# A graph network on one core: one branch for the program, a longer pass tail, and a reordered setup

## What was changed

In the setup: the test for equal keys in earlier columns works on 16-bit integers (keys times a mask, then one comparison), its sum is no longer taken by VectorE but added by TensorE to the folded rank sums, and the fold width goes from 24 to 12; one product is cut in two halves, each with its own signal; the mending of the previous pair's left-overs moves behind the products; SyncE stores the previous pair's weights and left-overs ahead of this pair's grid, and ScalarE copies the weights last. The tile number column is replaced by a slice of a row of bounds. In the passes: a pass's tail holds the next pass's steps 4 and 5 in place of step 4, the selectors for them, and the first load of messages; one wait for the last rows is dropped on TensorE's steps. The flag is tested once, around all nine passes.

```diff
-FOLD = 24
+FOLD = 12
     def done_early(p):
-        return EARLY + 1 if 0 < p < P_SAGE else 0
+        return EARLY + 2 if 0 < p < P_SAGE else 0
...
     # SyncE, setup: windows(i, u, known)
-            store_grid(q)
             if not (known and q == 0):
+                store_weights(q - 1)
                 store_left(q - 1)
                 if not (known and q == 1):
                     sp.wait_ge(lo_used, q - 1)
                     sp.sem_inc(sp_ran, 1)
                 load_back(q - 1)
+            store_grid(q)
...
     # SyncE, a pass's end
             store_rows(At(p, NT - 3))
-            store_rows(At(p, NT - 2))
-            if p < P_GCN:
+            if more:
+                sp.wait_ge(pair_summed, early_step(p + 1, 0).pairs())
+                load_oh(early_step(p + 1, 2))
                 sp.wait_ge(tile_summed, NT * p + CREDIT_T + 6 * CHUNK)
                 sp.wait_ge(sum_taken, NT * p + 6 * CHUNK)
                 reload(p, 5)
+            store_rows(At(p, NT - 2))
+            if more:
+                sp.wait_ge(pair_summed, early_step(p + 1, 1).pairs())
+                load_oh(early_step(p + 1, 3))
             store_rows(At(p, NT - 1))
-            if p < P_GCN:
+            if more:
+                load_msgs(At(p + 1, 0), 0)
                 sp.wait_ge(tile_summed, NT * (p + 1) + CREDIT_T)
                 sp.wait_ge(sum_taken, NT * (p + 1))
                 reload(p, 6)
...
     # TensorE, setup: place_pair(q, first)
             parts = NCLS // FOLD
+            for t, pieces in ((0, ((0, WC),)), (1, ((0, WC // 2), (WC // 2, WC)))):
+                by_column = folds[t][:, 0:WC * FOLD].rearrange("p (n c) -> p n c", c=FOLD)
+                for piece, (lo, hi) in enumerate(pieces):
+                    pe.wait_ge(sums_picked[t], q * len(pieces) + piece + 1)
+                    for a in range(parts):
+                        mm(by_column[:, lo:hi, :], eye_bf[:, :], prods[t][:, lo:hi, a * FOLD:(a + 1) * FOLD],
+                           start=a == 0 and piece == 0, stop=False)
+            pe.wait_ge(same_made, q + 1)
             for t in range(2):
-                pe.wait_ge(sums_picked[t], q + 1)
-                for a in range(parts):
-                    last = mm(folds[t][:, 0:WC * FOLD], eye_bf[:, :], prods[t][:, :, a * FOLD:(a + 1) * FOLD],
-                              start=a == 0, stop=a == parts - 1)
-                last.then_inc(rank_folded[t], 1)
+                by_column = folds[t][:, 0:WC * FOLD].rearrange("p (n c) -> p n c", c=FOLD)
+                mm(by_column, eye_bf[:, :], same[:, t, :, 0:FOLD], start=False, stop=False)
+                mm(by_column[:, :, 0:WC - FOLD], eye_bf[:, :], same[:, t, :, FOLD:WC], start=False, stop=True
+                   ).then_inc(rank_folded[t], 1)
...
     # TensorE, passes: in the steps ahead, `if a < 7` is now `if a < G_TILES`; a pass's end
+            end = At(p, NT - 1)
+            turn_sums(end)
+            if p < P_GCN:
+                pe.wait_ge(rows_loaded[EARLY], 16 * (p + 1))
+                oct_(early_step(p + 1, 0), 0)
+            first_product(end)
+            if p < P_GCN:
+                oct_(early_step(p + 1, 0), 1)
+            second_product(end)
+            if p < P_GCN:
+                pe.wait_ge(rows_loaded[EARLY + 1], 16 * (p + 1))
+                for m in range(OCTS):
+                    oct_(early_step(p + 1, 1), m)
+        with pe.If(full < 1):
+            for p in range(NPASS):
+                one_pass(p, False)
+        with pe.If(0 < full):
+            for p in range(NPASS):
+                one_pass(p, True)
...
     # ScalarE, setup: copy_slots(q, first); the weight copies stood beside the grid copies
+            if not first:
+                act.wait_ge(weights_stored, q * 96)
+                act.sem_inc(act_ran, 1)
+            for t in range(2):
+                a_(weight_out[t][0:GM].rearrange("p (k i b) -> p k i b", k=K, b=SB),
+                   ps_agg[t][0:GM, 512:512 + NCLS].rearrange("p (i k b) -> p k i b", k=K, b=SB), ACT.Copy,
+                   scale=room_all[0:GM, ds(q * 2 + t, 1)]).then_inc(weight_copied, 1)
...
     # ScalarE, a pass's end
             copy_turned(end)
+            if p < P_GCN:
+                copy_pair(early_step(p + 1, 0), 0)
             after_first(end)
...
             if p < P_GCN:
-                copy_pair(more, 1)
-                move_out(more)
+                copy_pair(early_step(p + 1, 1), 0)
             high(end)
+            if p < P_GCN:
+                copy_pair(early_step(p + 1, 1), 1)
+                move_out(early_step(p + 1, 1))
             middle(end)
...
     # VectorE, setup: rank_pair
-            if not first:
-                mend_left(q - 1)
                 for t in range(2):
                     dve.wait_ge(left_placed[t], q)
                 dve.sem_inc(dve_ran, 1)
-            rank_in_lower(0)
-            rank_in_lower(1)
-            v.tensor_tensor(same, key.rearrange("p t (n o) -> p t n o", o=1).to_broadcast([P, 2, WC, WC]),
-                            key.rearrange("p t (o n) -> p t o n", o=1).to_broadcast([P, 2, WC, WC]), ALU.is_equal)
-            dve.drain()
-            v.tensor_tensor(same, same, earlier.to_broadcast([P, 2, WC, WC]), ALU.mult)
-            dve.drain()
-            v.tensor_reduce(out=ahead, in_=same, axis=AX.X, op=ALU.add)
+            rank_in_lower(0, 0, WC)
+            rank_in_lower(1, 0, WC // 2)
+            rank_in_lower(1, WC // 2, WC)
+            v.tensor_tensor(same_keys, key_flat.rearrange("p t (o n) -> p t o n", o=1).to_broadcast([P, 2, WC, WC]),
+                            earlier.to_broadcast([P, 2, WC, WC]), ALU.mult)
+            dve.drain()
+            v.tensor_tensor(same.rearrange("p t n (h o) -> p (t n) h o", o=2),
+                            same_keys.rearrange("p t n (h o) -> p (t n) h o", o=2),
+                            key_i.rearrange("p t (n h) o -> p (t n) h o", h=1).to_broadcast([P, 2 * WC, WC // 2, 2]),
+                            ALU.is_equal).then_inc(same_made, 1)
+            if not first:
+                mend_left(q - 1)
             if spare_work is not None:
                 spare_work()
...
-            v.tensor_tensor(rank, rank, ahead, ALU.add)
-            dve.drain()
...
-            v.tensor_scalar(tile_col[:, :], tile_col[:, :], 2.0, None, ALU.add)
             dve.drain()
```

More of the change, by code:

```diff
@@ L171, in build @@
     key_i, lane_i = [c.take(4 * WC, i16).rearrange("p (t n o) -> p t n o", t=2, o=2) for _ in range(2)]
+    key_flat = c.take(2 * WC, i16).rearrange("p (t n) -> p t n", t=2)
+    same_keys = c.take(2 * WC * WC, i16).rearrange("p (t n m) -> p t n m", t=2, m=WC)
     same = c.take(2 * WC * WC, bf16).rearrange("p (t n m) -> p t n m", t=2, m=WC)
-    earlier = c.take(WC * WC, bf16).rearrange("p (o n m) -> p o n m", o=1, m=WC)
-    here, key, rank, ahead, left, left_sum, spare_pos, batch, own, placed, own_here = [
-        c.take(2 * WC, fp32).rearrange("p (t n) -> p t n", t=2) for _ in range(11)]
+    here, key, rank, left, left_sum, spare_pos, batch, own, placed, own_here = [
+        c.take(2 * WC, fp32).rearrange("p (t n) -> p t n", t=2) for _ in range(10)]
     own_type = c.take(2 * WC * K, fp32).rearrange("p (t n k) -> p t n k", t=2, k=K)
@@ L190, in build @@
     row_total = c.take(4, bf16)
-    span_f = c.take(NT, fp32)[0:1, :]
     left_base = c.take(2, fp32)
@@ L197, in build @@
     lo_two = c.take(2 * TILE_SLOTS, bf16)
+    earlier = c.take(WC * WC, i16).rearrange("p (o n m) -> p o n m", o=1, m=WC)
     lane_hot = [prod[:, a * WC * P:(a + 1) * WC * P].rearrange("p (n c) -> p n c", c=P) for a in range(2)]
@@ L205, in build @@
     n_tmp = sb("n_tmp", [P, NT], fp32)
-    tile_col = sb("tile_col", [P, 2], fp32)
     place_row = sb("place_row", [P, SLOTS], fp32)
@@ L298, in build @@
     std = sb("std", [P, NT], fp32)
+    span_f = std[0:1, :]
     rstd = sb("rstd", [P, 1], fp32)
@@ L341, in build @@
     sums_picked = [sem(f"sums_picked{i}") for i in range(2)]
+    same_made = sem("same_made")
     rank_folded = [sem(f"rank_folded{i}") for i in range(2)]
@@ L383, in build @@
     raw_written = [sem(f"raw_written{i}") for i in range(2)]
+    weight_copied = sem("weight_copied")
     weights_stored = sem("weights_stored")
@@ L573, in done_early, with early_step @@
     def done_early(p):
-        return EARLY + 1 if 0 < p < P_SAGE else 0
+        return EARLY + 2 if 0 < p < P_SAGE else 0
+    def early_step(p, n):
+        return Step(GSTEPS * p + EARLY + n)
     def next_chunk(at):
@@ L666, in store_grid, with store_weights @@
             sp.dma_start(two_tiles(q).rearrange("(t r) c -> r t c", t=2), grid_out[0:GM]).then_inc(grid_stored, 16)
+        def store_weights(q):
+            sp.wait_ge(weight_copied, q * 2 + 2)
+            sp.sem_inc(sp_ran, 1)
             for t in range(2):
@@ L727, in _ @@
             windows(7, u, True)
+        store_weights(WPAIRS - 1)
         store_left(WPAIRS - 1)
@@ L831, in one_pass @@
```

(76 more changed lines are left out.)

## What the kernel has to compute

```python
x = _layernorm(x + gated_network(x, ...))   # 4 steps: typed messages, segment sum, GRU cell
x = _layernorm(x + isomorphism_net(x, ...)) # 2 layers: segment_sum(x[src], dst), then an MLP
x = _layernorm(x + convolution(x, ...))     # degree-normalized segment sum, relu, batchnorm
x = _layernorm(x + weighted_mean(x, ...))   # segment_sum(x[src] * edge_weight, dst) / degree
# every layer's core:
msgs = feat[src]
agg = jax.ops.segment_sum(msgs, dst, num_segments=12500)
```

## Baseline

| | |
|---|---|
| median of 3 runs (lowest to highest) | 8242.77 us (8235.85 to 8251.61) |
| the profiled execution: its time / its span | 8249.7 us / 8247.9 us |
| VectorE busy | 6741.0 us, 82% |
| TensorE busy | 6295.5 us, 76% |
| GpSimd busy | 5075.7 us, 62% |
| ScalarE busy | 3801.6 us, 46% |
| granted TensorE clock, mean | 0.911 |

### One profiled run, no edit

One profiled execution on the slowest core, in us unless ns is written; L12 is line 12 of the kernel. 1 busy time (PEld: TensorE's weight loads), 2 busy tenths in 40 slices (PEclk: granted clock), 3 DMA queues, 4 the chain that ended last, 5 costly groups with the idle time before them and its releaser, 6 DMA issues.

```text
span 8247.9 us, 313730 instructions
## 1 busy us (share of the span) xinstructions
PE 6295.5 (76%) x128525; PEld 5416.9 (66%) x128526; DVE 6741.0 (82%) x12922; ACT 3801.6 (46%) x11010; POOL 5075.7 (62%) x4208
## 2 busy tenths in 40 slices
PE   3676767758988887888777778866668878874887
PEld 2333333358887887888777767766667777763777
DVE  8988888858887897888789967767768977776888
ACT  1444454545444554555677743321124432224665
POOL 2454544536655665666455568867777768875665
PEclk7889988889999999999999988888889988887999
DMA  3211111258888888888777788888988888874887
GB/s 93 77 58 53 59 53 54 65 151 213 209 215 218 220 219 217 215 216 227 197 187 188 197 225 238 237 236 239 237 245 231 235 239 235 232 201 139 221 216 187
DMA packets 1129626, 1524.78 MB, mean 185 GB/s; under 512 B 377756, under 2 KB 822525, under 8 KB 1125296
## 3 DMA queue, kind: packets, MB, share of 16 engines
q1 hardware_dynamic: 888528, 874.46, 40.6%
q10 hardware_dynamic: 126656, 456.61, 16.6%
q0 software_dynamic: 113056, 174.29, 11.8%
HBM read 965.84 MB, written 538.99 MB: 182 GB/s over the span
## 4 chain that ended last, share of the span: by engine, by line
DVE 43%; PE 19%; DMA 15%; DVEq 8%; issue 8%; ACT 3%; POOL 2%; SPq 2%; ACTq 0%; POOLq 0%
DVE work L1983 8%; DMA work<-bounce_f 8%; DVE work L1978 6%; PE ps_agg L1168 6%; DVE work L1948 5%; DMA bounce_f<-work 4%; PE ps_pair L1155 4%; DVE work L1962 3%; DVE work L1770 2%; POOL work L975 2%; DVEq L1787 2%; DVEq L1982 2%; DVE work L1762 1%; PE ps_gate L1063 1%; PE ps_agg L1190 1%
## 5 line engine op out<-in xcount | busy, mean ns | idle before, releaser
L975 POOL DMA_INDIRECT work<-node_rows,work x3528 | 4234.6, 1200 | 2055.7 <-issue 1252.2
L1168 PE MATMUL ps_agg<-work 120*128 120x64 bf16 x42336 | 1590.7, 198 | 733.2 <-DVE work L1983 690.4
L1168 PEld LDWEIGHTS ps_agg<-work 120*128 120x128 bf16 x42336 | 1497.7, 101 | 807.7 <-issue 797.5
L1155 PE MATMUL ps_pair<-rows_now,work 128*128 128x64 bf16 x44064 | 1718.3, 199 | 272.4 <-DMA work<-src_onehots 157.2
L1155 PEld LDWEIGHTS ps_pair<-rows_now,work 128*128 128x128 fp8e4 x44064 | 1603.0, 102 | 300.8 <-issue 286.4
L1978 DVE TENSOR_TENSOR work<-work 120x1024 f32<-120x1024 f32 x882 | 1077.4, 1222 | 524.6 <-DMA work<-bounce_f 516.4
L1423 ACT ACTIVATE work<-ps_pair 120x512 f32<-120x512 f32 x1632 | 954.0, 585 | 810.4 <-PE ps_pair L1155 627.0
L1190 PE MATMUL ps_agg<-work 128*128 128x64 bf16 x27048 | 1059.8, 195 | 116.0 <-DMA work<-node_rows,work 61.4
L1983 DVE TENSOR_TENSOR work<-work 120x1024 f32<-120x1024 f32 x882 | 1080.9, 1226 | 80.9 <-issue 2.1
L1948 DVE TENSOR_TENSOR work<-iota_bf,dl_all 120x2048 bf16<-120x2048 bf16 x882 | 1075.4, 1219 | 51.9 <-issue 20.6
L1190 PEld LDWEIGHTS ps_agg<-work 128*128 128x128 bf16 x27048 | 959.9, 99 | 208.4 <-issue 116.4
(11 more groups left out here) (342 smaller groups left out, 9955.0 us busy)
## 6 DMA issues: line engine op xcount, KB each, us to landing
bounce_f<-work ACTq DMA_DIRECT2D x918, 480.0 KB
work<-bounce_f SPq DMA_DIRECT2D x882, 480.0 KB
work<-src_onehots SPq DMA_DIRECT2D x918, 256.0 KB
work<-node_rows,work POOLq DMA_INDIRECT x3528
hs<-grid_vals SPq DMA_DIRECT2D x49, 960.0 KB, 4.9
node_rows<-stage SPq DMA_DIRECT2D x686, 48.0 KB
rows_now<-node_rows SPq DMA_DIRECT2D x42, 768.0 KB, 8.0
src_onehots<-work SPq DMA_DIRECT2D x17, 1536.0 KB, 8.5
```

What stands on the lines that cost most here:

```text
L975: pool.indirect_dma_start(out=ring[:, at.slot6() * LB + b, 0:3 * H], out_offset=None, in_=table_of(at.p), in_offset=bass.IndirectOffsetOnA ...
L1155: last = mm(to[:, a * H:(a + 1) * H], oh[s.buf()][:, EIGHT * m + a, :], rows_now[:, s.chunk() * CHUNK + EIGHT * m + a, x * H:(x + 1) * H], ...
L1168: last = mm(acc[:, to:to + H], hot, tops(thirds[at.two()])[0:ROWS, x, b, :], start=x == 0 and (b == 0 or p < P_GIN1 and b == GB // 2), sto ...
```

## A guess before measuring

VectorE's chain was taken to pace the setup, and the first messages' DRAM round trip to hold each next pass. 1.95 us times 49 pairs (about 95 us), 35 us and 10 us sum to 140 us: 8103 us, range 8035 to 8170 us.

## Measured

Change in run time: -0.47%.

The changed kernel took 8205.07 us (median of 5, 8186.45 to 8208.23) beside 8242.77 us of before (median of 5). The ratio is 0.9953, with a 95% interval of 0.9932 to 0.9973: faster by about 38 us, where 140 us were forecast. The profiled execution, 8186.45 us (span 8184.3 us), was the fastest of the five, so the two spans differ by more than the medians.

What follows compares the result with a forecast made beforehand.

Steps and rivals of the forecast that it cites:

- The instructions that VectorE saves in a pair: Setup pair: 0.45 us from shorter folded reductions and the dropped addition, 0.2 us net for the dropped tile counter.
- the shorter reductions and the dropped addition: Setup pair, VectorE: two shorter folded reductions and one addition dropped, together about 0.45 us a pair.
- the tile counter: Setup pair: dropping the tile counter, set against the added copy, gains 0.2 us net.
- the 16-bit comparison and the dropped sum: Setup pair: VectorE's 0.82 us comparison and 0.83 us sum, not counted as gain because TensorE's gate fold ended last.
- The wait ahead of the mended records: Setup pair, VectorE: of a 1.53 us wait, 1.3 us gained by the earlier left-over store and later mending.
- The pass ends: Between passes: first messages' DRAM round trip starts about 6 us sooner, taken as 5 us at seven ends, 35 us.
- the branches left out: Passes: leaving out the repeated branches takes away perhaps 10 us more.
- The way to a slower time: Setup: weight stores and copies ahead of the rank copy, more fold pieces; 4 us a pair, about 8395 us; slower 0.05.

Runs made afterwards that it cites:

- the setup part alone: The change's setup hunks only, with passes, tails and branches as before, against the kernel before: 8209.6 us beside 8242.27 us, ratio 0.9957.
- the pass part alone: The change's pass hunks only (early steps, earlier loads, one branch), setup as before, against the kernel before: 8222.75 us beside 8242.27 us, ratio 0.9979.

## Review

### Why the prediction was too large

The forecast was 140 us faster: 95 us in the setup, 45 us in the passes. The change brought 38 us (8205.07 beside 8242.77 us, ratio 0.9953, 0.9932 to 0.9973). The direction was right and the size was not. In the profiles the setup gave 31 us; the setup part alone made the kernel 33 us faster, the pass part alone 20 us.

**The instructions that VectorE saves in a pair: the sum right, by luck.** The forecast took 0.45 us for the shorter reductions and the dropped addition and 0.2 us for the tile counter, 0.65 us together, and no gain from the 16-bit comparison and the dropped sum, because TensorE's fold ended last there. Pairs of the setup loop went from 32.14 to 31.47 us, 0.67 us. That the fold ends last held: VectorE now finishes its comparison sooner and waits 0.9 us for the fold instead of 0.2. But the stretch from the first product past the reductions and the addition became 0.80 us shorter, not 0.45 (11.80 to 11.00 us), and the one with the tile counter, from the last placing of a pair to the next pair's first one-hot, became 0.17 us longer (2.43 to 2.60 us) where a gain of 0.2 us was counted. The two errors cancel.

**The wait ahead of the mended records: this is the step that failed.** The forecast took 1.3 us a pair, 64 us over 49 pairs, for moving the mending behind the products and storing the left-overs earlier. It was worth nothing. In a pair VectorE makes two one-hots, TensorE sums them by rank, ScalarE copies these rank sums out, and VectorE's first product needs the copy. VectorE starts this product 5.35 us after the end of the pair's first one-hot, and started it at 5.33 us before the change, when the copy of the rank sums ended at 5.24 us: with that copy where it was, less than 0.1 us was to be had. With the mending alone put back to its old place, a pair took 31.51 us instead of 31.47 us. Besides, the 1.53 us that the forecast read was the wait of one pair; over 41 pairs it was 0.84 us in the mean. The rest of the 1.3 us had to come from an earlier rank copy, and two things hold that copy to the same time as before:

- ScalarE's queue. The copy stands behind the left-over copies, which wait for a store. The forecast put the late store down to the grid store ahead of it, which took SyncE 0.34 us to issue; but six weight stores, issued one by one over 2.6 us (828.34 to 830.89 us of the span before), stood there too, and the change left them there. So SyncE issued the left-over store 6.6 us after VectorE had finished the left-overs before the change and 6.0 us after it with the change, in the mean of 41 pairs. What that gained, two weight copies took up that now stand ahead of the rank copy and hold it for 0.47 us each.
- TensorE's clock. With the change the 18 rank sums took 3.10 us at a granted clock of 1.00 in 5 of 41 pairs and 4.73 us in the mean of the others, at a mean granted clock of 0.65, so in part at 1.2 and in part at 2.4 GHz. TensorE had stood idle before them, for 3.1 us in the mean of the slow ones. Fast rank sums became rarer with the change: 5 pairs (5 to 9 in traces of the same setup) where it had been 16 (18 in another trace of the old setup).

The runs showed both. With the stores of left-overs and weights put ahead of everything else in SyncE's turn, ScalarE's wait ahead of the left-over copies fell from 5.74 to 0.19 us, but the product started only 0.25 us sooner, as TensorE's rank sums now ended last. With 40 empty products on TensorE in the idle gap as well, it started 1.2 us sooner than with the change, and the kernel took 8136.81 us (ratio 0.9868, 0.9845 to 0.9890). The setup was then 62.5 us shorter than with the change, and 93.5 us shorter than before: about the 64 us that the forecast had counted for this wait, and the 95 us that it had counted for the setup, but only with the six weight stores out of the way and TensorE's clock raised, of which the forecast had neither. The main cause of the small result is therefore that VectorE's freed time in the setup ran into a rank copy held by ScalarE's queue and by TensorE's rank sums: this step was forecast at 64 of the 140 us and gave none of them.

The Trainium skill says of the clock, on its page "TensorE: Matmul & The Clock Gate", in Part 1, "the default state is throttled, and activity releases the throttle". By that rule empty work in the gap should bring the sums back to the higher level; the trace agrees, with 1.00 in place of 0.68 over the rank sums of two pairs, with and without the empty products, and 35 of 41 pairs at the higher level in place of 7.

**The pass ends: right where they were read, but not at the end of the kernel.** The forecast took 5 us at each of seven pass ends and 10 us for the branches left out. A pass's first tile did start 6.4 us sooner, 45 us in all, and the issue gap of 3.58 us at the first pass end is gone from the chain; what the branches alone gave was not measured. But the pass part alone made the kernel only 20 us faster (ratio 0.9979, 0.9962 to 0.9997). The forecast took it that a pass which starts sooner also ends as much sooner. That is the second step that failed: in the mean of five traces with the changed passes against two with the old ones, 6.3 us of lead at the first tile were 2.2 us by tile 30 and 2.4 us at the last tile, 17 us over seven passes. In tiles 1 to 20 TensorE waited 50 us for gathered rows, summed over seven passes (47 to 60 us in the five traces), where it had waited 3 us (3 and 14 us in the two), while its wait for VectorE's message parts fell only from 96 to 63 us. With the gathers taken from the table of one pass before, so that they need not wait for the last rows, their wait was 0 and tile 30 came 5.4 us ahead of the old passes, but the wait for message parts was 97 us again. So the gathers took back a good part of the lead; how much of the time they account for is not settled, as that kernel's 8178.75 us lie 26 us below the change's with intervals that overlap.

**The way to a slower time** that the forecast named, weight stores and weight copies ahead of the rank copy, was real but small. The six stores had stood ahead of the left-overs before the change as well, and the two copies cost 0.94 us a pair and not 4 us, against 0.8 us by which the left-over copies ahead of them had come forward.

### What to carry to other kernels

When a wait is removed, look for what the next instruction needs besides, and when that arrives: here the profile named a wait of 1.53 us for the mended records, but the rank copy that the product needs too ended, in the mean, within 0.1 us of the product's start, so removing the first wait alone gave nothing. Read such a wait over many turns of the loop: that of one pair was nearly twice the mean of 0.84 us. Where a start is moved forward, follow the lead to the end of the stage: of 6.3 us at a pass's first tile, 2.2 us were left by its tile 30. A store moved up in a queue is earlier only by what still stands ahead of it. Where a product on TensorE stands between two steps of another engine, read the granted clock over that product as well as its length at the other level.

### What was not expected of the hardware

That TensorE's rank sums, behind idle gaps of 3.1 us in the mean, ran in part at the lower clock in 36 of 41 pairs (4.73 us at a mean granted clock of 0.65, against 3.10 us at 1.00), and that 2.39 us of empty products in this gap, which add work to TensorE, made the kernel 42 us faster (8136.81 beside 8179.22 us, both with the stores put early and alike but for the empty products; ratios to the kernel before of 0.9868 and 0.9933, with intervals that do not overlap).
